# A small transformer on eight cores: the order of the first block's key and query loads, and zero products on TensorE before, between and after the first products of three stages

**Trace summary.** The page is one execution under the profiler, slowest core; times in us unless marked ns, Lnnn a source line. Parts: engine busy times, 40 slices in busy tenths (PEclk is TensorE's granted clock), DMA queues, the critical chain, the costliest instruction groups (busy, mean ns, idle before and its releaser), DMA issues. The chain is left out here.

```text
span 904.9 us, 16302 instructions; the slowest of 8 cores (890.0 to 904.9 us)
## 1 busy us (share of the span) xinstructions
PE 786.1 (87%) x4858; PEld 390.6 (43%) x4858; DVE 458.3 (51%) x785; ACT 471.5 (52%) x1010; POOL 164.9 (18%) x233
## 2 busy tenths in 40 slices
PE   4829998898988988898998998968799999998998
PEld 3404422323223244456655555632212222247898
DVE  3118687685664025765355454336767877004321
ACT  4405777777777833444445254322257888851121
POOL 5312021131201204321040230120100011013200
PEclk9759999999999998999999999985569999996999
DMA  7856700110100407300000000069100074106100
GB/s 153 114 126 114 108 1 28 34 48 16 39 1 15 118 3 212 107 1 2 1 1 1 1 0 2 1 100 162 20 1 2 14 188 161 52 1 167 44 1 12
DMA packets 55024, 49.19 MB, mean 54 GB/s; under 512 B 22313, under 2 KB 46014, under 8 KB 54942
## 3 DMA queue, kind: packets, MB, share of 16 engines
q1 hardware_dynamic: 54942, 48.16, 24.3%
HBM read 40.48 MB, written 6.05 MB: 51 GB/s over the span
## 5 line engine op out<-in xcount | busy, mean ns | idle before, releaser
L879 DVE TENSOR_REDUCE first_mx<-first_ps 128x2 f32<-128x1024 f32 (+4 forms) x136 | 144.2, 1096 | 77.1 <-PE first_ps L949 55.1
L854 ACT ACTIVATE first_prob<-first_ps 128x512 f32<-128x512 f32 (+4 forms) x272 | 135.0, 562 | 41.2 <-PE first_ps L975 29.9
L879 DVE TENSOR_REDUCE last_mx<-last_ps 128x2 f32<-128x1024 f32 (+1 forms) x104 | 117.9, 1179 | 37.2 <-PE last_ps L949 36.8
L854 ACT ACTIVATE last_prob<-last_ps 128x512 f32<-128x512 f32 (+1 forms) x208 | 112.2, 596 | 30.1 <-PE last_ps L975 29.1
L975 PE MATMUL last_ps<-last_late_qpack,last_late_kpack 112*128 112x512 bf16 (+1 forms) x208 | 67.6, 398 | 4.5 <-ACT last_prob L854 3.4
L975 PE MATMUL first_ps<-first_cross_qpack,first_cross_kpack 112*128 112x512 bf16 (+1 forms) x208 | 64.5, 383 | 5.5 <-ACT first_prob L854 4.1
L990 PE MATMUL last_ps<-last_prob,all_late_vals 128*17 128x512 f32 (+3 forms) x536 | 58.4, 509 | 0.8 <-ACT last_work L838 0.8
L990 PE MATMUL first_ps<-first_prob,first_cross_vals 128*17 128x512 f32 (+2 forms) x496 | 56.5, 529 | 0.7 <-ACT first_work L838 0.6
L949 PE MATMUL last_ps<-last_late_kpack,last_late_qpack 48*128 48x512 bf16 (+1 forms) x256 | 42.6, 393 | 8.7 <-DVE last_mx L879 8.2
L975 PEld LDWEIGHTS last_ps<-last_late_qpack,last_late_kpack 112*128 112x128 bf16 (+1 forms) x208 | 17.0, 99 | 72.0 <-issue 69.6
L1931 PE MATMUL local_ps<-local_hnT,local_w 128*128 128x256 f32 (+1 forms) x192 | 45.9, 389 | 1.6 <-DVE local_hnT L1763 1.1
(11 more groups left out here) (336 smaller groups left out, 1277.5 us busy)
## 6 DMA issues: line engine op xcount, KB each, us to landing
tail_w<-in_L_ffn_W SPq DMA_DIRECT2D x8, 1024.0 KB, 12.9
first_cross_kpack<-cross_kspill SPq DMA_DIRECT2D x24, 200.1 KB, 7.8
last_late_kpack<-late_kspill SPq DMA_DIRECT2D x24, 200.1 KB, 8.1
moe_w<-in_L_ffn_W SPq DMA_DIRECT2D x8, 512.0 KB, 8.1
local_w<-in_L_ffn_w SPq DMA_DIRECT2D x2, 1364.0 KB
late_kspill<-first_beside_parts SPq DMA_DIRECT2D x6, 300.8 KB, 3.0
first_work<-first_den_spill SPq DMA_DIRECT2D x28, 64.0 KB, 2.1
first_cross_qpack<-cross_qspill SPq DMA_DIRECT2D x24, 64.0 KB, 2.3
```

The lines of the kernel that those rows point to most:

```text
L854: nc.scalar.activation(prob[0:rows, i % PROBS, q0:T], ps[0:rows, SCORE_BANK + i % S2_RING, q0:T], ACT.Exp, scale=SCALE).then_inc(exp_done, 1)
L879: nc.vector.tensor_reduce(out, src, AX_X, ALU.max).then_inc(jobs.taken["dve"], 1)
```

**Starting point.**

| | before |
|---|---|
| time, median of 2 runs | 908.34 us (907.66 to 909.03) |
| profiled execution, its own time | 906.5 us |
| its span, slowest core (the eight: 890.0 to 904.9) | 904.9 us |
| mean granted TensorE clock of the cores | 0.925 to 0.944 |
| busy: PE, DVE, ACT, POOL | 87%, 51%, 52%, 18% |
| DMA share, 40 to 54 us of the span | 0.77 to 1.11 |
| three products that place the parts of one head: granted clock 1.00 (at 90.19 us) | 0.85 us |
| the same at granted clock 0.50 (at 628.66 us) | 1.53 us |
| six zero products of 128x512 in the local layers (at 351.94 us) | 1.48 us |
| products of the local layers' second keys, x4 (at 356.73 us) | 3.54 us |
| the same form, x4, at 370.06 us | 1.96 us |

**Computes.**

```python
x = x + _L0_xattn_ref(_layernorm(x), ctx_512, ...)                 # causal self-attention plus attention to ctx, 16 heads of 16
x = x + _L0_ffn_ref(_layernorm(x), ...)                            # two layers of local attention (8 heads of 64, window 128) and a gated MLP
x = x + _L1_xattn_ref(_layernorm(x), ctx_512, ctx_512, ...)        # attention to ctx, 16 heads of 16
x = x + _L1_ffn_ref(_layernorm(x), ...)                            # 8 experts, the 2 best of each token, 80 places each
# per batch: x is 512 x 256, ctx_512 is 1601 x 128, all float32
```

**Patch.** It touches TensorE's programs and SyncE's order, and no value that is computed. In the preparation of `first`, SyncE stores the parts of all first-half keys and queries, then issues the LEAD loads of keys and of queries, and stores the second-half queries last; the REST loads go to the start of `attend`. Warm-up products multiply 512 columns of bf16 zeros in place of 128 of the float32 identity. Zero products are added before the context's transposes (10), before the first queries (12 in `first`, 3 in `last`), at the end of each preparation (14), after each look of the opening in `last` (1), and in the local layers before the first jobs (`HELD`). The four products that zero the sums' bank follow the opening instead of leading it.

```diff
-WARM_UP = 12
+WARM_UP, TILL_NEXT = 12, 14
 def stay_warm(nc, bank, k, times):
-    for _ in range(times):
-        nc.tensor.matmul(bank[:, 0:P], k["ident"][:], k["ident"][:], start=True, stop=True)
+    keep_warm(nc, bank, k, times)
@@ prepare, SyncE
-                last_unit = {}
-                for job in spilled:
-                    last_unit[by_name[job[1]], job[0], job[2]] = unit_of[job]
-                tasks = list(last_unit)
+                tasks = list(dict.fromkeys((by_name[job[1]], job[0], job[2]) for job in spilled))
                 now = [task for task in tasks if task[2] == 0]
...
                 for job in spilled:
-                    split.spill(sp, unit_of[job])
-                    task = by_name[job[1]], job[0], job[2]
-                    if cross is not None and task in now and unit_of[job] == last_unit[task]:
-                        ready(sp, *task)
-                        for rows in (LEAD, REST):
-                            pack(sp, *task, rows)
+                    if job[2] == 0:
+                        split.spill(sp, unit_of[job])
+                for task in now:
+                    ready(sp, *task)
+                    pack(sp, *task, LEAD)
+                for job in spilled:
+                    if job[2]:
+                        split.spill(sp, unit_of[job])
                 setup["ready"] = ready
-                if cross is None:
-                    for task in now:
-                        ready(sp, *task)
-                        pack(sp, *task, LEAD)
-                first = (now if cross is None else []) + [(it, "k", 0) for it in keys_stored]
+                first = now + [(it, "k", 0) for it in keys_stored]
@@ prepare, TensorE
                     if job == ("cT", 0):
+                        keep_warm(nc, ps[:, 7, :], k, 10)
                         pe.wait_ge(kv_in, n_kv)
...
+                    if cross is not None and job[0] == "q" and job[1:] == (context.name, 0):
+                        keep_warm(nc, bank, k, 12)
+                    if cross is None and job[0] == "q":
+                        keep_warm(nc, bank, k, 3 if job[2] == 0 else 0)
...
+                if len(order) >= len(jobs.banks):
+                    pe.wait_ge(*jobs.taken_at(order[-len(jobs.banks)][0]))
+                keep_warm(nc, ps[:, jobs.banks[len(order) % len(jobs.banks)], :], k, TILL_NEXT)
@@ attend, TensorE
+            for job, _ in opening:
+                make(job)
+                if groups[0][0].placed and job[0] == "look":
+                    keep_warm(nc, ps[:, AV_BANK, :], k, 1)
             for i in range(NT):
                 ins = nc.tensor.matmul(ps[:, AV_BANK, i * P:(i + 1) * P], k["sum_rows"][:], k["onesb"][:],
                                        start=True, stop=True)
-            for job, _ in opening:
-                make(job)
@@ local layers
-HELD = {("qT", 0, 0): 2, ("kT", 0, 0): 6, ...
+HELD = {("k", 0, 0): 3, ("v", 0, 0): 6, ("q", 1, 0): 6, ("k", 1, 0): 6, ("v", 1, 0): 4, ("qT", 0, 0): 1, ("kT", 0, 0): 2, ...
```

More of the change, by code:

```diff
@@ L1379, in local_schedule @@
     return list(slots.values())
-HELD = {("qT", 0, 0): 2, ("kT", 0, 0): 6, ("qT", 1, 0): 5, ("kT", 1, 0): 2, ("qT", 2, 0): 4, ("kT", 2, 0): 2, ("qT", 3, 0): 4,
+HELD = {("k", 0, 0): 3, ("v", 0, 0): 6, ("q", 1, 0): 6, ("k", 1, 0): 6, ("v", 1, 0): 4, ("qT", 0, 0): 1, ("kT", 0, 0): 2, ("qT", 1, 0): 5, ("kT", 1, 0): 2, ("qT", 2, 0): 4, ("kT", 2, 0): 2, ("qT", 3, 0): 4,
         ("kT", 3, 0): 2, ("wo", 0, 0): 3, ("wo", 1, 0): 3, ("sh", 0, 1): 3, ("qT", 0, 1): 2, ("qT", 1, 1): 4, ("kT", 1, 1): 2,
```

**After the run.** New time over old: 0.9701, so faster.

The changed kernel takes 881.63 us (median of 11 runs, 878.66 to 889.16), against 909.1 us for the kernel before on the same chips; the ratio is 0.9701, with a 95% interval of 0.9678 to 0.9724. That is 27.5 us, 3% faster. All ratios here compare undisturbed runs alone, while the medians are over all runs, so the two need not agree to the last digit. The profiled execution took 882.36 us, its slowest core 880.8 us.

A forecast was written before the change was run, and what follows sets the result against it. Two waits were said to decide, first TensorE idle until SyncE ends the first block; the late block had a low clock and VectorE-bound looks. 908.3 - 18 - 9 + 1 = 882, said as 884 us for a possible LEAD wait; range 873 to 897.

The forecast's parts named there:

- The first look 15 us earlier, at 48: First block: early query store and halved loads free SyncE near 44 to 46, so the first look comes 15 us earlier.
- The fear that REST would be missed later: First block: if the zeros do not lift the clock, its gain is lost again to REST loads landing late.
- 3 us more from a first block that opens at the full clock: First block's opening: its first 8 us ran at clock 0.50; zeros before it should save 3 us.
- 9 us from the late block (12 if the clock holds): Late block: filled gaps hold the clock high; 12 us if it holds, nothing if not, counted as 9.
- The discount for a clock that might not hold: Late block: the gain counted as 9 us instead of 12, since it is nothing if the clock fails to hold.
- VectorE bounds the looks: Late block, looks until the first score: VectorE, already 17.73 of 20 us busy, leaves only about 4 us to gain.
- 1 us lost in the local layers: Local layers: added zero products lengthen the path, partly offset by less idle and faster second keys; counted as plus 1 us.
- Nothing from the warm-ups: Warm-up products: no change in time, since their columns are as many as before.
- Slower if the clock does not rise, 914 us: Whole kernel: zeros that do not lift the clock delay late opening, looks and local layers; first block's gain lost; 914 us.
- 2 more for a look that may wait: First block: the first look may wait for the LEAD bytes, raising the forecast from 882 to 884 us.

**Why the prediction was right, and where its terms were off.**

The forecast was 884 us (873 to 897), 881.63 us was measured, and the direction and both main causes were as forecast; that the two numbers lie so near is in part luck, as the sum below shows. The main cause of the gain is SyncE's order of work in the first preparation, which stores the first queries' parts early and leaves half of the loads to later: alone it made the kernel 1.4% faster (897.96 us, ratio 0.9864), the first look (the first product of the first attention) coming 14.0 us earlier (61.6 to 47.6). The second is the granted clock of TensorE in the late block, held up by zero products: with these alone the kernel took 897.78 us, again 1.4% less than before (ratio 0.986).

- **The first look 15 us earlier, at 48.** Right. It came at 47.7 us as mean of the cores, 13.9 us earlier, and at 49.07 on the core that was read; another run of the same first block gave 45.5, so its time is known to some 2 us. The forecast named two means, the queries' parts stored early and half the loads left to later (REST, which only the first full score needs). With the early store alone the look came at 55.3, so the store is worth 6 to 8 us and the later REST loads 7 to 8. The fear that REST would be missed later did not come true: the opening took 48.0 us, before it 47.9.
- **3 us more from a first block that opens at the full clock.** This step missed. The opening did not shrink. The forecast let the zeros carry the clock into the opening and counted no wait between them. On the core that was read the 14 zeros ended at 42.9 us, TensorE waited 6.17 us for the queries' loads, and the clock was at 0.57 in the window from 45 to 50 us and at 0.50 from 50 to 55. With 20 more zeros up to the look the opening took 46.0 us, so the term was 2 us at most and not 3, and these zeros held up the look by some 4 us, for the loads had landed long before they ended. In another run of the changed first block three cores waited only 1.5 to 2.2 us behind the 14 zeros, and these opened in 45.9 us without more.
- **9 us from the late block (12 if the clock holds).** The mechanism was right, the size too low: 11.5 us, of which 3.4 come up to the first look, where some 5 were forecast, 4.5 in the looks, where 4 were, and 3.6 after the first score, where 3 were. The reading that the clock was at 0.50 from 600 to 670 us was too coarse: on that core it was up from 606.2 to 609.6 and from 616.4 to 619.8, and on three other cores the first placing products ran at the full clock already. The discount for a clock that might not hold was not needed, because of one detail: the zero after each look. Without it, but with the 17 zeros around the preparation, the clock fell to 0.50 soon after the looks began and the kernel was no faster than before within the interval (0.9968, 0.9909 to 1.0027). In the kernel before, TensorE was idle for 0.2 to 1.3 us at a time in the looks, waiting for VectorE, and never for more than 1.81 us between 616 and 670 us; yet the clock fell at 619.8 and stayed down for 51 us. The Trainium skill, TensorE: Matmul & The Clock Gate, "A second HAM failure mode: psum-queue depth-cycling", tells of a clock that goes down and up again when TensorE idles briefly but often between groups of matmuls. The trace agrees that the clock can be lost with no idle time over 1.81 us; but here it did not come back between the groups, it stayed down for those 51 us.
- **VectorE bounds the looks.** Right: it was busy 5.00 of 5 us in most windows after the change, up from 17.73 of 20, which left the clock little to give there: from the first look to the first score it took 41.5 us before and 37.0 after, as mean of the cores.
- **1 us lost in the local layers.** Near: +1.3 us, but five kernels with the old zeros there spread from 253.4 to 254.7 us, so this is hardly clear of noise. Between two traces of one core the new zeros place the first transposed queries 2.5 us later, counted from the first query product. Whole times don't settle the term.
- **Nothing from the warm-ups.** Nearly. The experts' stage grew by 0.6 us, which was not forecast: on four of the eight cores the clock fell ahead of a group of products there, as the last section shows.
- **Slower if the clock does not rise, 914 us.** It rose, so this way was not measured. The run nearest to it, with the late zeros but none after the looks, lost the clock in the looks and was not slower than before (0.9968).

The sum as it came: -13.9 in the first preparation, -11.5 in the late block, +3.2 in the rest, -22.2 us as mean of the cores in one profiled execution each. The forecast had -18, -9 and +1, and 2 more for a look that may wait: 4 us too many in the first block, 2.5 too few in the late one and 2 us lost elsewhere that it did not have, misses that in part cancel. The medians fell by 27.5 us. Of the 5.3 us between, 1.8 are the slowest core against the mean (5.3 us above it before, 3.5 after) and 3.3 are the profiled executions, that of before 2.6 us below its median (906.5 and 909.1), that of after 0.7 above (882.36 and 881.63).

**What to carry to other kernels.**

Before a barrier, let the queue that issues transfers do first what the next stage's first product needs, and leave the rest behind the barrier: a store that is ready but stands in line behind loads that nobody awaits yet costs its whole wait. Filler products paid here where they kept a stretch of many short waits busy; check on the trace that they end neither long before the wait does nor after it, and that the engine next in line (here VectorE) leaves room for the gain. Test each group of fillers by itself: here one per look carried most of the late block's gain, those of the first preparation gave up to 2 us on the few cores whose wait behind them was short, and those of the local layers nothing that was measured. And before reading 1 or 2 us from a stage, look how far that stage moves between runs in which its code is the same.

**What the runs showed of the hardware.**

Fillers that run at the full clock end sooner, and the clock can be lost in the gap behind them. In the experts' stage 14 fillers precede a wait for the routing. In the kernel before they were products of the identity and took 5.84 us on core 5, at the lower clock for most of it, which left 0.81 us idle; the 16 products behind them (two records each) took 8.85 us. PE's timeline of the same core after the change, with fillers of zeros:

```profile
801.48 3.18 PE L228 MATMUL moe_ps<-all_zeros 128*128 128x512 bf16 x14
808.12 0.17 PE L2242 MATMUL moe_ps<-moe_takenb,moe_before 128*128 128x8 bf16 x1 [3.46 <-DVE moe_takenb L2116]
...
810.90 10.15 PE L2251 MATMUL moe_ps<-moe_onehot,moe_xn 128*128 128x320 f32 x32
```

The fillers ran at the full clock and left 3.46 us idle; the granted clock was 0.71 from 806 to 808 us and 0.50 from 808 to 812, and the 16 products took 10.15 us. In the three kernels with fillers of zeros these took 3.18 us on 17 of 24 cores, and on 9 of the 17 the products behind them took over 10 us. On the other seven cores the fillers took 4.85 to 5.91 us, at most 1.80 us stayed idle, and the products took 8.85.

It is the clock, and not the zeros, that made the fillers fast. The kernel with the late block's zeros alone still has the identity here, and on five of its eight cores these fillers too ran at the full clock. PE's timeline of its core 5:

```profile
821.15 3.37 PE L223 MATMUL moe_ps<-all_ident 128*128 128x128 f32 x28
827.79 0.17 PE L2246 MATMUL moe_ps<-moe_takenb,moe_before 128*128 128x8 bf16 x1 [3.28 <-DVE moe_takenb L2120]
...
829.56 8.85 PE L2255 MATMUL moe_ps<-moe_onehot,moe_xn 128*128 128x320 f32 x32
```

On none of these five did the products behind take longer than 8.85 us, with 3.28 us idle where the fillers of zeros left 3.46, nor on any of the 35 other cores of the five kernels with the identity. So the long gap makes the loss possible and not certain. Whether the 0.18 us more, the zeros as data or chance separates the 9 of 17 from the 0 of 5 was not tested.
